# One ScalarE softplus function in place of six activations and GpSimd's three sums, and a third drive tile that GpSimd multiplies in 20 of 32 steps instead of 7

**Profile.** The page is one execution under the profiler, slowest core; times in us unless marked ns, Lnnn a source line. Parts: engine busy times, 40 slices in busy tenths (PEclk is TensorE's granted clock), DMA queues, the critical chain, the costliest instruction groups (busy, mean ns, idle before and its releaser), DMA issues. The chain is left out here.

```text
span 1586.0 us, 15022 instructions; the slowest of 8 cores (1574.4 to 1586.0 us)
## 1 busy us (share of the span) xinstructions
PE 1411.6 (89%) x4504; PEld 421.5 (27%) x4504; DVE 1366.6 (86%) x1173; ACT 939.4 (59%) x1473; POOL 1264.0 (80%) x574
## 2 busy tenths in 40 slices
PE   3689999999999999989998999899999899964986
PEld 1122222222222222222222222222222222211432
DVE  2199999999999999999999999999999999904474
ACT  3665566666566656675666566666666545313584
POOL 3079898989899999899899989999999899711352
PEclk9779999999999999999999999999999899956997
DMA  5344543344334334343344434343434343102000
GB/s 149 70 101 92 122 113 93 86 130 109 86 109 119 97 97 120 90 122 98 95 111 111 112 92 115 100 108 103 113 94 115 96 108 98 47 5 57 1 1 20
DMA packets 75083, 146.79 MB, mean 93 GB/s; under 512 B 16309, under 2 KB 17689, under 8 KB 74874
## 3 DMA queue, kind: packets, MB, share of 16 engines
q1 hardware_dynamic: 75002, 145.84, 35.6%
HBM read 90.73 MB, written 4.65 MB: 60 GB/s over the span
## 5 line engine op out<-in xcount | busy, mean ns | idle before, releaser
L922 POOL TENSOR_TENSOR hs<-hs,c_all 128x1536 f32<-128x1536 f32 x256 | 881.4, 3447 | 112.4 <-DVE hs L838 78.9
L838 DVE TENSOR_TENSOR_SCAN hs<-decay,drive 128x1024 f32<-128x1024 f32 (+1 forms) x456 | 804.7, 1801 | 5.4 <-ACT decay L662 5.4
L662 ACT ACTIVATE decay<-dd,a_neg 128x504 f32<-128x504 f32 x712 | 457.2, 704 | 260.2 <-DVE hs L838 239.6
L831 DVE TENSOR_TENSOR drive<-dd,b_bank 128x1024 f32<-128x1024 f32 (+1 forms) x456 | 429.3, 981 | 26.5 <-PE b_bank L478 20.8
L478 PE MATMUL b_bank<-proj,sel 32*128 32x512 f32 x512 | 291.6, 649 | 59.6 <-DVE drive L831 58.6
L492 PE MATMUL y_a<-hs,fold 128*64 128x512 f32 x1024 | 287.0, 640 | 3.8 <-POOL hs L922 3.4
L468 PE MATMUL y_a<-zeros 128*128 128x512 bf16 x1126 | 289.4, 389 | 0.0
L468 PEld LDWEIGHTS y_a<-zeros 128*128 128x128 bf16 x1126 | 101.2, 100 | 247.5 <-issue 158.9
L535 PE MATMUL work<-pad,w_tap 97*128 97x512 f32 x270 | 148.7, 684 | 5.7 <-POOL pad L946 2.9
L478 PEld LDWEIGHTS b_bank<-proj,sel 32*128 32x128 f32 x512 | 75.9, 185 | 284.4 <-DVE drive L831 212.2
L492 PE MATMUL y_b<-hs,fold 128*64 128x512 f32 x512 | 136.2, 611 | 0.0
(11 more groups left out here) (192 smaller groups left out, 1185.8 us busy)
## 6 DMA issues: line engine op xcount, KB each, us to landing
c_all<-crow_scratch SPq DMA_DIRECT2D x512, 128.0 KB, 3.1
dd<-stage SPq DMA_DIRECT2D x192, 256.0 KB, 4.4
b_all<-crow_scratch SPq DMA_DIRECT2D x112, 128.0 KB, 3.2
crow_scratch<-proj SPq DMA_DIRECT2D x8, 256.0 KB, 3.1
image<-in_x SPq DMA_DIRECT2D x4, 384.0 KB, 7.1
act_scratch<-hs SPq DMA_DIRECT2D x1, 1536.0 KB, 8.1
hact<-act_scratch SPq DMA_DIRECT2D x8, 192.0 KB, 2.7
hprep<-act_scratch SPq DMA_DIRECT2D x7, 192.0 KB, 3.4
```

The costliest lines, as they stand in the source:

```text
L662: i = act.activation(dst[:, :, lo:hi], src[:, :, lo:hi], ACT.Exp, scale=a_neg[:, k, t, n:n + 1])
L831: dve.tensor_tensor(drive[:, tiles, :], dd[:, place_no(c, k) % PLACES, tiles, 1, :], b_bank[:, :].rearrange("p (o t) -> p o t", o=1).broad ...
L838: dve.tensor_tensor_scan(dst, dec, drv, 0.0, ALU.mult, ALU.add).then_inc(done, 1)
L922: pool.tensor_tensor(r, r, c_all[:, at(c, NS, s) % CRING, :].rearrange("p (o t) -> p o t", o=1).broadcast_to([128, TILES, T]), ALU.mult).t ...
```

**Old kernel.**

- median of 3 runs: 1587.6 us (1586.1 to 1589.82)
- profiled execution, slowest core (3): span 1586.0 us; die medians 1583.5 and 1582.5 us
- PE busy, matmuls: 1411.6 us, 89%
- DVE busy: 1366.6 us, 86%
- POOL busy: 1264.0 us, 80%
- ACT busy: 939.4 us, 59%
- transfers: 146.79 MB, 93 GB/s

**Reference program.**

```python
dts = jnp.einsum('bkrl,kdr->bkdl', dts, dt_w)
delta = jax.nn.softplus(dts + dt_b[None, :, :, None])
A = -jnp.exp(A_logs).reshape(K, DN, N)
...
def step(h, inp):
    u_l, d_l, B_l, C_l = inp
    dA = jnp.exp(d_l[..., None] * A)
    h = h * dA + (d_l * u_l)[..., None] * B_l[:, :, None, :]
    y = jnp.einsum('bkdn,bkn->bkd', h, C_l)
    return (h, y)
```

**Modification.** Softplus becomes one activation of ScalarE with a function table of its own, between two table loads. GpSimd and VectorE keep only the product with x. `POOLED` holds 20 steps of 32 instead of 7. As pooled steps now follow each other, ScalarE waits before the third tile's exponential until the scan of the step before has read the one PSUM bank. `KEEP` and `ROOM` fall by 2 passes. The buffers `ex`, `lg` and `low` go, and `squares` takes their place where the layer norm borrowed `lg`.

```diff
-POOLED = (6, 10, 13, 20, 23, 26, 29)
+POOLED = (3, 4, 5, 7, 8, 10, 11, 12, 14, 15, 17, 18, 20, 21, 23, 24, 26, 27, 29, 30)
...
-        ("dt", 2): (1, 1, 2, 3), ("dt", 3): (7, 7, 8, 9), ("dt", 4): (9, 10, 11, 12),
+        ("dt", 2): (1,), ("dt", 3): (7,), ("dt", 4): (9,),
...
-OWN, KEEP, ROOM = 10.5, 19, 22
+OWN, KEEP, ROOM = 10.5, 17, 20
...
                 for t in range(TILES):
+                    if t == TILES - 1 and s in POOLED and s - 1 in POOLED:
+                        act.wait_ge(scanned, at(c, NS, s))
                     dst = decay_c[:, :] if t == TILES - 1 and s in POOLED else decay[:, back, s % RING, t, :]
...
-                if c or v:
-                    act.wait_ge(dt_pool, at(c, NV * DT_POOL, DT_POOL * (v - 1) + DT_SUM))
...
-                act.activation(ex[:, :], work[:, :], ACT.Abs).then_inc(dt_act, 1)
-                act.activation(stage[:, v % STAGES, 0, :], work[:, :], ACT.Relu).then_inc(dt_act, 1)
-                done(1)
-                act.activation(ex[:, :], ex[:, :], ACT.Exp, scale=-1.0).then_inc(dt_act, 1)
-                done(3)
-                act.activation(low[:, v % 2, :], ex[:, :], ACT.Identity, bias=1.0).then_inc(dt_act, 1)
-                done(4)
-                act.activation(lg[:, :], low[:, v % 2, :], ACT.Ln).then_inc(dt_act, 1)
-                act.activation(low[:, v % 2, :], low[:, v % 2, :], ACT.Identity, bias=1.0, scale=-1.0).then_inc(dt_act, 1)
+                act.preload_act_table_set("softplus")
+                act.activation(stage[:, v % STAGES, 0, :], work[:, :], ACT.Softplus).then_inc(dt_act, 1)
+                act.preload_act_table_set("natural_log_exp_and_others")
...
-                    if part == 0:
-                        pool.wait_ge(dt_act, at(c, NV * DT_ACT, DT_ACT * (n + 1)))
-                        pool.wait_ge(dt_pool, at(c, NV * DT_POOL, DT_POOL * n))
-                        pool.tensor_tensor(low[:, n % 2, :], low[:, n % 2, :], ex[:, :], ALU.add).then_inc(dt_pool, 1)
...
+                    pool.wait_ge(dt_act, at(c, NV, n + 1))
+                    pool.tensor_tensor(tile[:, 1, :], tile[:, 0, :], xs[:, c % 2, 2 if kind else k % 2, :],
+                                       ALU.mult).then_inc(dt_pool, 1)
```

More of the change, by code:

```diff
@@ L101 @@
     "gpsimd": {
-        ("dt", 2): (1, 1, 2, 3), ("dt", 3): (7, 7, 8, 9), ("dt", 4): (9, 10, 11, 12),
-        ("dt", 5): (16, 16, 17, 18), ("post", 1): (21, 21), ("dt", 0): (22, 22, 23, 24), ("dt", 1): (24, 24, 25, 26), ("prep", VAR): (30,),
+        ("dt", 2): (1,), ("dt", 3): (7,), ("dt", 4): (9,),
+        ("dt", 5): (16,), ("post", 1): (21, 21), ("dt", 0): (22,), ("dt", 1): (24,), ("prep", VAR): (30,),
     },
@@ L207, in space_block @@
         cent = hprep
-        sq = lnv = lg[0:C]
+        sq = lnv = squares
         norm_gb = sb("norm_gb", [C, 2])
@@ L393, in copy_unit @@
                 k, kind = DELTAS[v]
-                sp.wait_ge(dt_pool, at(c, NV * DT_POOL, DT_POOL * (v + 1)))
+                sp.wait_ge(dt_pool, at(c, NV, v + 1))
                 sp.sem_inc(unit_seen, 1)
@@ L671, in silu @@
                 if c >= 2:
-                    act.wait_ge(*((dt_pool, at(c - 2, NV * DT_POOL, NV * DT_POOL)) if i < 2 else
+                    act.wait_ge(*((dt_pool, at(c - 2, NV, NV)) if i < 2 else
                                   (post_pool, at(c - 2, GATED, GATED))))
@@ L874, in first_units @@
                 tile = stage[:, n % STAGES, :, :]
-                done = lambda i: dve.wait_ge(dt_pool, at(0, NV * DT_POOL, DT_POOL * n + i))
-                dve.wait_ge(dt_act, DT_ACT * (n + 1))
-                if n:
-                    done(0)
-                dve.tensor_tensor(low[:, n % 2, :], low[:, n % 2, :], ex[:, :], ALU.add).then_inc(dt_pool, 1)
-                dve.tensor_tensor(tile[:, 0, :], lg[:, :], tile[:, 0, :], ALU.add).then_inc(dt_pool, 1)
-                done(DT_SUM)
-                dve.tensor_tensor(tile[:, 0, :], tile[:, 0, :], low[:, n % 2, :], ALU.add).then_inc(dt_pool, 1)
-                done(DT_DELTA)
+                dve.wait_ge(dt_act, n + 1)
                 dve.tensor_tensor(tile[:, 1, :], tile[:, 0, :], xs[:, 0, 2 if kind else k % 2, :], ALU.mult).then_inc(dt_pool, 1)
@@ L948, in work_part @@
                 elif what == "dt" and (c or n >= 2):
-                    done = lambda i: pool.wait_ge(dt_pool, at(c, NV * DT_POOL, DT_POOL * n + i))
                     k, kind = DELTAS[n]
                     tile = stage[:, n % STAGES, :, :]
-                    if part == 0:
-                        pool.wait_ge(dt_act, at(c, NV * DT_ACT, DT_ACT * (n + 1)))
-                        pool.wait_ge(dt_pool, at(c, NV * DT_POOL, DT_POOL * n))
-                        pool.tensor_tensor(low[:, n % 2, :], low[:, n % 2, :], ex[:, :], ALU.add).then_inc(dt_pool, 1)
-                    elif part == 1:
-                        pool.tensor_tensor(tile[:, 0, :], lg[:, :], tile[:, 0, :], ALU.add).then_inc(dt_pool, 1)
-                    elif part == 2:
-                        done(DT_SUM)
-                        pool.tensor_tensor(tile[:, 0, :], tile[:, 0, :], low[:, n % 2, :], ALU.add).then_inc(dt_pool, 1)
-                    elif part == 3:
-                        done(DT_DELTA)
-                        pool.tensor_tensor(tile[:, 1, :], tile[:, 0, :], xs[:, c % 2, 2 if kind else k % 2, :],
-                                           ALU.mult).then_inc(dt_pool, 1)
+                    pool.wait_ge(dt_act, at(c, NV, n + 1))
+                    pool.tensor_tensor(tile[:, 1, :], tile[:, 0, :], xs[:, c % 2, 2 if kind else k % 2, :],
+                                       ALU.mult).then_inc(dt_pool, 1)
                 elif what == "post":
```

13 lines of the change are left out of this document (2 added, 11 removed).

**Effect.** Run time went down by 4.0%.

The changed kernel takes 1525.7 us (median of 4 runs, 1524.5 to 1529.3) where the kernel before took 1586.9 on the same chip. The ratio is 0.9602 [0.9559, 0.9646]. The profiled execution spans 1523.1 us on core 2, with die medians of 1520.1 and 1520.0.

A forecast was written before the change was run, and what follows sets the result against it. VectorE was taken to bound the kernel, with 1307.1 of 1586.0 us in the scan steps. The sum 1586.0 - 41 - 21 + 15 = 1539 us for the profiled execution gave a forecast of 1540 us, range 1515 to 1567.

The forecast's parts named there:

- Term 1: VectorE's scan steps: 104 more pooled steps, each 0.40 us shorter, give -41 us.
- Term 2: ScalarE: its wait for GpSimd's sums goes, and with it VectorE's 21.1 us of waiting for decays: -21 us.
- Term 3: GpSimd: at 147.3 us per chunk against VectorE's 154 it does not hold VectorE up: 0.
- SyncE and the transfers: SyncE's queue: it has room for 2 x 104 added transfers of 128 KB, counted as 0.
- Term 4: TensorE: fewer zeros leave idle gaps, the clock falls, row B comes late, 25 us where 10.3 were: +15 us.
- TensorE copes: Rival, 2 in 10: VectorE's waiting for row B stays at 10 us or vanishes, 1525 to 1515 us.
- the case that I had made the likeliest: The forecast's own case, 1540 us with a range of 1530 to 1552, a bit over 1 in 2.
- ScalarE is late in a new way: Rival, 1 in 10: the exponential into the single bank starts late in four steps per chunk, 26 us back, 1566.
- GpSimd falls behind: Rival, 1 in 20: GpSimd's backlog reaches 5.6 us, some 3 us per chunk, 24 us back, 1564.
- Table loads cost more: Rival, 1 in 50: another 1.3 us per ScalarE table load makes three of six units late, 48 us, 1588.

The follow-up runs named there:

- softplus_only: Changed kernel with the 7 pooled steps and the zeros of before, keeping the new softplus: 1562.0 us, ratio 0.9834 to the kernel before.
- sums_earlier: Kernel before, old softplus kept, three entries of GpSimd's table moved so a unit's sums come one step earlier: 1562.3 us, ratio 0.9835.
- pooled_only: Kernel before with its old softplus, plus 20 pooled steps, ScalarE's new wait and two passes of zeros fewer: 1618.0 us, ratio 1.019.
- double_loads: Changed kernel with two more table loads in each unit of delta: 1567.2 us, ratio 0.9878 to the kernel before.
- early19_p13: Changed kernel with 19 and 22 passes, three more matmuls on zeros ahead of row B choices of steps 31, 0, 1, and step 13 pooled: 1533.0 us.

**Why the prediction was right or wrong.**

The sum gave 1539 for the profiled execution, and 1523.1 came. The steps, one by one:

- **Term 1 (-41 us): right, a little high.** From the medians of the step lengths (72 pooled steps after an ordinary one 4.61, 88 after a pooled one 4.64, 72 ordinary ones after a pooled one 5.05, 24 after an ordinary one 5.02) a scan stage without stalls takes 1224.3 us, where it was 1263.8: -39.5.
- **Term 2 (-21 us): right in size and cause.** VectorE's 21.1 us of waits for decays are 0.0, and no new ones came: the exponentials into the one bank wait for VectorE (57.9 us in all) and are ready in time. Two different edits, softplus_only and sums_earlier, each remove them. The unit takes 3.2 us as read from the gate's rows. (The decay behind the new wait is ready at 2.3 + 0.664 = 3.0 us and not at 3.1; nothing hangs on it.) ScalarE's groups and timeline:

```profile
L715 ACT ACT_TABLE_LOAD x48 | 61.6, 1283 | 35.7 <-PE work L565 35.2
...
L716 ACT ACTIVATE stage<-work 128x512 f32<-128x512 f32 x48 | 28.7, 597 | 0.5
L662 ACT ACTIVATE second<-dd,a_neg 128x504 f32<-128x504 f32 x160 | 107.6, 673 | 58.1 <-DVE hs L823 57.9
```

```profile
653.05 1.28 ACT L715 ACT_TABLE_LOAD   x1 [0.28 <-PE work L565]
654.35 0.60 ACT L716 ACTIVATE stage<-work 128x512 f32<-128x512 f32 x1
654.97 1.28 ACT L717 ACT_TABLE_LOAD   x1
```

  The activation starts 0.02 us after the load's end. The Trainium skill, "ScalarE: Activation LUTs", section "What ACT_TABLE_LOAD costs", gives a load of about 1283 ns, and this trace agrees (1283); it adds a drain of about 1380 ns for a switch, and of that these rows show none.
- **Term 3 (0): right for this change.** Nothing on VectorE waits for `drive_c`, and GpSimd's drives themselves wait for nothing, as its group shows:

```profile
L914 POOL TENSOR_TENSOR drive_c<-dd,b_all 128x512 f32<-128x512 f32 x160 | 204.4, 1277 | 0.0
```

  pooled_only shows what it looks like otherwise: 170 us of GpSimd's work per chunk in place of 147 turn the same table into a loss.
- **SyncE and the transfers (0): right for this table, wrong as a reason.** I read "room" from 662 us of waiting. The queue waits in order, and what counts is what stands behind a waiting transfer. One pooled step more, at 13, made the copy late by over 3 us at its worst and cost 16 us.
- **Term 4 (+15 us): the mis-sized term.** Waits for row B in the stage went from 10.3 to 15.6 us, +5.3 and not +15. The mechanism was there: gaps of 1.44 us, falls of the clock behind them, 0.99 to 0.96 in the stretch of the earlier trace rows, and 6 us back with the zeros of before. What failed is the step "I take one in three with 1.04 us on average", and in it the price. I took the granted clock of every step on the profiled core and called each run of steps below 0.95 a fall. There were 17 before and there are 23 now, nearly the one in three (24) that I took. But they cost 15.6 us together, 0.68 each. The losses of steps 2 to 5 and of step 18 (2.45 us, in two chunks) all stand behind nine of them, where TensorE has heavy side work next. Behind the other 14, at steps 7, 16 and 22 to 26, no step is longer: the slower TensorE is still done in time. In waiting, the outcome lies between the forecast (25 us) and the rival "TensorE copes" (10 or none), nearer the rival, and the time is the rival's 1525. So the whole range held, but not the case that I had made the likeliest.

These make +1.5 and -9.7 of the 16 us by which the sum missed. Another 3.4 us were won ahead of and behind the stage, for which I had counted nothing; 1.6 of them are no more than the cores differ by, as the first step starts between 77.1 and 80.3 us on the eight cores of the changed kernel. The last 4 are rests within the stage (11.9 us before, 7.7 after) that I don't tie to an instruction; the table gives -18.9 us for the lost time as a whole where the waits give -21.1 + 5.3 = -15.8.

Of the rivals, "ScalarE is late in a new way", "GpSimd falls behind" and "Table loads cost more" show no trace in the changed kernel. But I overrated ScalarE's and SyncE's room: double_loads and early19_p13 each turn it into 16 to 42 us of loss by a small step.

**What to carry to other kernels.**

Before pricing a fall of TensorE's clock, find what stands behind the gap: here it cost time only where the work up to the next hand-over didn't fit at the lower level, in nine falls of 23. An "issue" wait that names nobody is worth finding in the code, as it may be had back by moving three entries of a table (24 us here), without the rewrite. And where an in-order queue waits for buffers, its waiting time is no measure of its room: look at what stands behind the waiting transfer.

**What the hardware showed that I had not expected.**

- Table loads cost their 1283 ns and no more, even four in a unit: the starts of successive loads are 1.29 us apart.
- Softplus with its own table takes 597 ns for 128x512, as the first activation of the old chain did (594).
- Without zeros the cores' mean granted clock was 0.81 to 0.84 and the kernel still took 1574.3 us, less than before the change. Its eight cores then lay between 1537.8 and 1573.0 us, by and large those with the higher clock first, where the changed kernel's lie within 7.4 us.
